# Slot scatters two at a time, attention filler over twelve steps, three banks for the shared down products, diagonals per token tile

## The edit

Four things are changed. The 64 scatters of the token list, issued before in one piece after the copy of step 298, are now issued two behind each of the copies 30 to 61 (steps 184 to 370). The 16 filler matmuls of 16 attention steps lie in twelve steps and no longer in ten; the second projection of a block is taken out of PSUM one step after its block's end, and `qk` waits at each block of queries for the projections that it needs, where before it waited at each pair of heads for all eight. The shared down products of the first three groups alternate between PSUM banks 0, 1 and 2 (0 and 1 are those of the hidden items), where before all used bank 2. The diagonals of a token tile are made three tiles ahead of their use, where before all 64 were made first, and they lie elsewhere in SBUF.

```diff
-    dg = [bv_(129 + t if t < 12 else 133 + t, 512) for t in range(NT)]
+    dg = [bv_(145 + t if t < 12 else 117 + t, 512) for t in range(NT)]
...
             for n in range(10 * hp - 10, 10 * hp) if hp else ():
                 e.wait_ge(a_ex, 4 + 6 * n)
                 pack(n)
-            if hp == 5:
-
-                e.wait_ge(d_dsp, 1)
-                e.wait_ge(li_st, 16)
-                e.wait_ge(jp_ld, 32)
-                for n in range(64):
-                    e.indirect_dma_start(out=list_d.ap(), out_offset=bass.IndirectOffsetOnAxis(ap=slotk[:, n:n + 1], axis=0),
-                                         in_=tokid[:, n % 16:n % 16 + 1], in_offset=None).then_inc(tl_st, 16)
+                if n == 30:
+                    e.wait_ge(d_dsp, 1)
+                    e.wait_ge(li_st, 16)
+                    e.wait_ge(jp_ld, 32)
+                if 30 <= n < 62:
+                    for m in range(2 * (n - 30), 2 * (n - 30) + 2):
+                        e.indirect_dma_start(out=list_d.ap(), out_offset=bass.IndirectOffsetOnAxis(ap=slotk[:, m:m + 1], axis=0),
+                                             in_=tokid[:, m % 16:m % 16 + 1], in_offset=None).then_inc(tl_st, 16)
...
-            if s % 64 == 0:
-                e.wait_ge(d_kq, 8 * (hp + 1))
+            if s % 16 == 0:
+
+                e.wait_ge(d_kq, 8 * hp + 5 + qb)
...
-                    if q == 4 or q == 9:
-                        fill = kq(hp + 1, 2 * (w % 4) + q // 9)
-                    if 4 <= q < 14:
-                        for _ in range(2 if (q - 4) % 5 < 3 else 1):
+                    if q == 4 or q == 10:
+                        fill = kq(hp + 1, 2 * (w % 4) + q // 10)
+                    if q >= 4:
+                        for _ in range(2 if (q - 4) % 3 == 1 else 1):
                             next(fill)
...
+                e.wait_ge(d_sd, 32 * G)
...
-                e.wait_ge(d_hs, 16 * G + 4 * (t // 4) + 4)
-                e.wait_ge(d_sd, n)
+                e.wait_ge(d_hs, 16 * G + 16)
+                if n >= 3:
+                    e.wait_ge(d_sd, n - 2)
                 for k in range(4):
-                    m = e.matmul(bank(2), hid[:, k, t * 128:(t + 1) * 128], wds[G % 2][:, k, hf * 512:(hf + 1) * 512],
+                    m = e.matmul(bank(n % 3), hid[:, k, t * 128:(t + 1) * 128], wds[G % 2][:, k, hf * 512:(hf + 1) * 512],
...
-            e.wait_ge(d_dg, 1)
+            e.wait_ge(d_dg, t + 1)
...
-            if hp + 1 < NP and s % 16 in (9, 14):
-                kq_ev(hp + 1, 2 * ((s % 64) // 16) + s % 16 // 14)
+            if s >= 16 and s % 16 == 0 and (s - 1) // 64 + 1 < NP:
+                kq_ev((s - 1) // 64 + 1, 2 * (((s - 1) % 64) // 16) + 1)
+            if hp + 1 < NP and s % 16 == 10:
+                kq_ev(hp + 1, 2 * ((s % 64) // 16))
...
-                e.tensor_add(ys, ys, bank(2)).then_inc(d_sd, 1)
+                e.tensor_add(ys, ys, bank(n % 3)).then_inc(d_sd, 1)
...
+        def diag(t):
+            for k in range(4):
+                i = e.tensor_scalar(dg[t][:, k * 128:(k + 1) * 128], ident_bf[:], wk[:, k * 16 + t:k * 16 + t + 1], None, ALU.mult)
+            i.then_inc(d_dg, 1)
...
+        for t in range(3):
+            diag(t)
         for t in range(NT):
-            for k in range(4):
-                i = e.tensor_scalar(dg[t][:, k * 128:(k + 1) * 128], ident_bf[:], wk[:, k * 16 + t:k * 16 + t + 1], None, ALU.mult)
-        i.then_inc(d_dg, 1)
-        for t in range(NT):
+            if t + 3 < NT:
+                diag(t + 3)
             if t < 6:
                 shared(SH + 2 + t)
```

## The computation

```python
xn = layernorm(x)
# attention
scores = q @ k.T / 8 + rel_emb[h, i - j + T - 1]
att = softmax(scores) @ v
# mixture of experts: 16 experts of 256 hidden, 4 for each token
topk_idx, w, _ = _route(xn, router_w, correction_bias)
routed = sum over the 4 chosen e of w * (silu(xn @ gate_w[e]) * (xn @ up_w[e])) @ down_w[e]
# shared expert with 2048 hidden
shared = (silu(xn @ shared_gate_w.T) * (xn @ shared_up_w.T)) @ shared_down_w.T
out = x + att + shared + routed
```

## The kernel as it stood

| what | value |
|---|---|
| time, median of 3 runs | 2149.13 us (2123.01 to 2155.5) |
| the profiled execution | 2128.99 us, span 2127.4 us on core 3 |
| spans of the eight cores | 2092.0 to 2127.4 us |
| TensorE matmul busy | 1766.8 us (83%) |
| VectorE, ScalarE, GpSimd busy | 1037.3, 1017.5, 466.7 us |
| mean granted TensorE clock, core 3 | 0.932 |
| the 64 scatters of the token list on GpSimd (L485) | 63.0 us busy, first one at 971.35 us |

### Its profile

One profiled execution on the slowest core, in us unless ns is written; L12 is line 12 of the kernel. 1 busy time (PEld: TensorE's weight loads), 2 busy tenths in 40 slices (PEclk: granted clock), 3 DMA queues, 4 the chain that ended last, 5 costly groups with the idle time before them and its releaser, 6 DMA issues.

```text
span 2127.4 us, 32631 instructions; the slowest of 8 cores (2092.0 to 2127.4 us)
## 1 busy us (share of the span) xinstructions
PE 1766.8 (83%) x10330; PEld 828.4 (39%) x10330; DVE 1037.3 (49%) x1940; ACT 1017.5 (48%) x1296; POOL 466.7 (22%) x466
## 2 busy tenths in 40 slices
PE   3799988887998999994169998997899789979696
PEld 1344444544432222331013223664465446535332
DVE  5462277765547877773047776223322332233331
ACT  3445456653267888883058887432233223313200
POOL 3311122221000011105601011551122112211254
PEclk9899999998999999997579999998999999999998
DMA  7222523255078566561166822656466646766367
GB/s 195 62 53 44 93 70 90 85 115 119 1 180 138 107 119 103 96 118 31 3 101 86 122 66 85 213 204 211 152 216 207 205 162 208 229 177 184 124 193 221
DMA packets 103184, 275.84 MB, mean 130 GB/s; under 512 B 40816, under 2 KB 41200, under 8 KB 96880
## 3 DMA queue, kind: packets, MB, share of 16 engines
q0 software_dynamic: 57568, 174.39, 37.5%
q1 hardware_dynamic: 45456, 99.39, 14.3%
HBM read 282.70 MB, written 83.58 MB: 172 GB/s over the span
## 4 chain that ended last, share of the span: by engine, by line
PE 66%; DVE 9%; issue 8%; DMA 7%; ACT 5%; another core or an unknown queue 3%; POOL 1%; DVEq 0%; SPq 0%; ACTq 0%; POOLq 0%
PE ps L903 10%; PE ps L793 9%; PE ps L878 7%; PE ps L574 5%; PE ps L779 5%; PE ps L912 5%; ACT arena L1156 5%; PE ps L765 5%; PE ps L889 4%; PE ps L551 3%; PE ps L677 3%; DMA arena<-wall_d,small 2%; DVE arena L1577 2%; PE ps L819 2%
## 5 line engine op out<-in xcount | busy, mean ns | idle before, releaser
L1156 ACT ACTIVATE arena<-ps 128x1024 bf16<-128x1024 f32 x512 | 508.4, 1027 | 200.3 <-PE ps L779 94.2
L1548 DVE TENSOR_TENSOR arena<-arena 128x1024 bf16<-128x1024 bf16 x512 | 344.9, 687 | 219.3 <-ACT arena L1156 142.9
L793 PE MATMUL ps<-arena 128*65 128x512 bf16 x1024 | 328.5, 404 | 24.5 <-DVE arena L1548 24.2
L779 PE MATMUL ps<-arena 64*128 64x512 bf16 x1024 | 206.0, 398 | 109.3 <-issue 80.0
L903 PE MATMUL ps<-arena 128*128 128x512 bf16 x1024 | 231.1, 379 | 0.0
L878 PE MATMUL ps<-arena 128*128 128x256 bf16 x1504 | 178.3, 278 | 7.3 <-DMA arena<-wall_d,small 5.4
L500 POOL DMA_INDIRECT arena<-xn_d,small x94 | 89.7, 954 | 426.4 <-PE ps L867 369.6
L779 PEld LDWEIGHTS ps<-arena 64*128 64x128 bf16 x1024 | 50.6, 93 | 323.2 <-issue 321.6
L1050 ACT CAST arena<-ps 128x512 bf16<-128x512 f32 x94 | 55.1, 586 | 243.1 <-PE ps L889 240.0
L878 PEld LDWEIGHTS ps<-arena 128*128 128x128 bf16 x1504 | 150.3, 100 | 41.3 <-issue 14.6
L765 PE MATMUL ps<-arena 128*128 128x512 bf16 x512 | 160.5, 388 | 5.6 <-DVE arena L1372 3.4
(11 more groups left out here) (183 smaller groups left out, 2314.6 us busy)
## 6 DMA issues: line engine op xcount, KB each, us to landing
wall_d<-wall POOLq DMA_DIRECT2D x72, 512.0 KB, 6.0
os_d<-arena SPq DMA_DIRECT2D x47, 512.0 KB, 3.1
arena<-x SPq DMA_DIRECT2D x32, 512.0 KB, 4.4
arena<-erel_d SPq DMA_DIRECT2D x16, 992.0 KB, 8.3
arena<-wall_d SPq DMA_DIRECT2D x24, 512.0 KB, 6.3
x_d<-arena SPq DMA_DIRECT2D x16, 512.0 KB, 2.6
arena<-x_d SPq DMA_DIRECT2D x16, 512.0 KB, 13.0
y<-arena SPq DMA_DIRECT2D x16, 512.0 KB
```

Of the source, the lines that this page charges most:

```text
L779: k = e.matmul(bank(2 * (s % 2) + h2), kb_[hp % 2][r, kc * 128:(kc + 1) * 128], qb_[hp % 2][r, qb * 512:(qb + 1) * 512], start=True, stop= ...
L793: k = e.matmul(bank(4 + 2 * (w % 2) + h2)[0:65], v1[:, kc, hd * VW:hd * VW + 65], attn[s % 4][:, h2 * 512:(h2 + 1) * 512], start=(kc == 0) ...
L1156: e.activation(attn[s % 4], ps[:, (s % 2) * 1024:(s % 2) * 1024 + 1024], AF.Exp).then_inc(a_ex, 1)
L1548: e.tensor_tensor(av_, av_, est[hp % 2][:, :, f0:f0 + 512], ALU.mult).then_inc(d_bm, 1)
```

## Expected

TensorE or what feeds it was taken to bound every changed stage; minus 80, 50, 9 and 20 us sum to minus 159, giving about 1990 from 2149 or 1968 from 2127; chosen 1978 us, range 1940 to 2040.

## On the chip

Faster: a run takes 7.7% less time than it did.

The changed kernel takes 1974.99 us (median of 4 runs, 1967.98 to 1995.07) where the kernel before takes 2137.44 us (median of 4, 2123.01 to 2155.5). That is 162 us less by the medians; the ratio is 0.9228, 95% interval 0.9123 to 0.9333, so 7.7% less.

The account below looks back on a forecast made before the run.

Parts of the forecast that it names:

- scatters two behind each copy: Attention stretch with the scatters: some 90 us lost, 10 us kept as the remaining price, so minus 80 us.
- three banks for the shared down products: Shared down products: 65 waits of 64.2 us nearly all hidden, some taken back by late expert weights, minus 50 us.
- diagonals per token tile: Before the final sums: the 15.3 us delay falls to about a fifth, gathers may end later, minus 9 us.
- filler and its waits: Attention: the 14.9 us of waits at head pairs go, a more even filler gives perhaps 6 more, minus 20 us.
- two bases: Starting times for the sum of minus 159 us: 2149 us, giving about 1990, and the profiled 2127, giving 1968.
- long steps without a visible reason: Attention: scatters however spaced cause the long steps, each pair stopping the engines 3 us or more beside a copy.
- the way to the other side: Spaced scatters win nothing and weight gathers bound the experts: 20 to 30 us left, about 2115 us; within 2%, chance 0.05.
- instruction fetches held up by small packets: Scatter stretch: ScalarE's 12.47 us wait for one activation, read as instruction fetches queued behind the scatters' small packets.

## Review

### Why the prediction was right

It said 1978 us, and 1975 us was measured. Of the four terms of its sum two had the right size and two did not.

| term | predicted | measured, stage (attention or experts) on the median core | and on the time |
|---|---|---|---|
| scatters two behind each copy | 80 us | 39 us | 51 us |
| three banks for the shared down products | 50 us | 69 us | 104 us or more |
| diagonals per token tile | 9 us | 10 us | |
| filler and its waits | 20 us | 21 to 27 us | |

The main cause of the measured outcome is the PSUM banks: with the down products of the shared expert put back into one bank alone, the expert stage grew from 630.6 to 699.6 us, and the kernel took 2076.7 us at the fastest and 2092.7 us in the median in place of 1975.0 us. The second is the scatters: with them alone put back into one piece it took 2026.2 us.

That the total came within 3 us is luck in good part. By the stages the scatters gave 41 us less than predicted and the banks 19 us more; by the time, 29 us less and at least 54 us more. The parts measured on the time add up to more than the whole, so they aren't shares of it. The forecast was also a value chosen between two bases, 1990 us from the median of before and 1968 us from its profiled execution.

**The scatters, 80 us predicted.** The step was: about 90 us are lost in the burst, and two scatters behind each copy drain before the engines run dry, at a remaining price of 10 us. The loss was real: TensorE was busy 47 of 140 us there. (Those 47 us are at a lower clock than the stretch that they were set against. By count, 187 matmuls at a pace of 839 in 180 us are 40 us of work, so that core lost 100 us.) Over all cores the attention takes 594 us without any scatter, 670 us with the burst and 631 us with two behind each copy. So the burst cost 76 us on the median core and the spaced scatters still cost 38 us, not 10 us: 23 us on the median of cores 0 to 3, 66 us on the slowest core. That remaining price is the term that was most mis-sized. What the prediction feared for it, long steps without a visible reason, isn't there: TensorE's waits for nothing visible before the scores are 1.1 us or less on every core. It is the k and q weights of the next head pair, which go through the same GpSimd queue, that land late. One k load, issued at 904 us on core 5, held TensorE until 967 us, at a share of busy DMA engines of 1.00 where it had been 0.65. With these loads issued 36 steps earlier and nothing else changed, that wait went on four cores, fell to 14 to 24 us on the other four, and the kernel took 1955.6 us, a gain in time that isn't clear of noise. The prediction did see that a stream of scatters keeps the DMA engines busy beside the copies, but only as the way to the other side, and gave it nearly no weight. The Trainium skill, on the page "DMA: Bandwidth & Descriptors", section "Queues, rings and completion order", says that each DMA engine goes round-robin between the queues that have work, and, of the queues fed by SyncE and ScalarE, that descriptors are taken in ring order. The trace agrees with the first as far as it goes: the weight loads lie in the scatters' queue and took up to 69.7 us (a Wq load) from issue to landing on core 5, while the relative-term loads of 992 KB in SyncE's queue were slowed less, from a median of 10.4 us before to 24.4 us. That GpSimd's queue keeps ring order no run here shows by itself.

**How the burst cost what it did.** The prediction read it as instruction fetches held up by small packets, from core 3 alone. On four of the eight cores of that same execution nothing like this is seen: they ran on for the first part of the burst and then waited once, 66 to 74 us, for the Wk load that stands behind the 64 scatters in GpSimd's program. With the scatters moved behind that load in the kernel before, that wait went, the cores of one die still made attention steps of 5 to 18 us (once 26 us), where a step takes little over 1 us otherwise, and the kernel took 2130 us beside 2125 us. So they are two effects. What makes the long steps is not shown, and the trace speaks against the fetch. Here are the queues' packets on core 3 of before in the burst, and then on core 5 of the other die in the same 65 us (packets, MB, share of the DMA engines):

```profile
q0 software_dynamic: 1664, 0.03, 1.9%
```

```profile
q1 hardware_dynamic: 288, 2.03, 36.3%
q0 software_dynamic: 1605, 0.57, 18.4%
q8 instruction: 2, 0.03, 0.6%
q14 instruction: 3, 0.02, 0.5%
```

Five long steps of core 3 came to their end in that stretch, and the trace has no packet of an instruction queue (q8, q14) in it. The other three cores of its die have one to three. So the landing of such a packet didn't end each wait, as far as the trace records them, and the cause stays open.

**The banks, 50 us predicted.** The step was: the waits are 64.2 us, nearly all go, and late expert weights take some back. The second half is right, they took about 19 us. The first half counted only what the profile books as idle. An item (four matmuls into one bank) that waited for the bank started 1.96 us after the one ahead of it, and with three banks 0.86 us; 65 times 1.10 us are 72 us. Less 19 us for the weights that would be 53 us, and 69 us were measured between the kernels with one and three banks. Core 0 shows the whole of its 72 us: the 67.8 us of waits for the bank are gone, the waits for expert weights are 16 us longer, and the 384 matmuls of these items are busy for 87.8 and not 108.2 us, while TensorE's other work in that stage sums to the same. Of these 20 us about 10 are the lost overlap of items. The rest are matmuls that ran slower; the granted clock of the stage is 0.96 with one bank and 0.98 with three, which fits but wasn't isolated.

**The diagonals, 9 us, and the filler, 20 us.** Before, TensorE waited 8.1 to 15.6 us for all 64 diagonals; with the banks put back but the diagonals made per tile, the stage that ends at that wait took 699.6 and not 709.7 us, 10 us less. No run put the diagonals back alone, and the cores of one execution differ by more than that, so the 10 us rest mainly on the waits that are gone. The seven waits at the head pairs, 14.9 us together, are gone too, and the attention without its waits for Wk fell from 609 to 619 us (the four cores of before without the long steps) to 585 to 598 us with the new filler and the scatters in one piece. With the old filler put back alone it was 21 to 27 us longer than in the changed kernel.

### What to carry to other kernels

Where one engine fills a single buffer that another empties, price an item by its start-to-start time with and without the wait, not by the booked wait: here 1.10 us an item and not 0.94 us. Small indirect DMAs cost in the queue behind them; spacing them out keeps the engines going, but whatever the next stage needs through the same queue must be issued earlier by the new time to landing. And look at all cores before naming a mechanism: the same burst was a crawl on one die and one long wait on the other.

### What the runs showed of the hardware that was not expected

During a burst of 64 scatters of 128 four-byte entries, the four cores of one die crawl, with attention steps of 5 to 21 us (once 26 us), while the four of the other die run on until they need a load that stands behind the scatters. In three profiled executions it was once cores 0 to 3 and twice cores 4 to 7 that crawled. On some crawling cores the DMA engines are nearly idle at the same time (core 3 before):

```profile
985.00:1050.00 65.00, 8.88 (x22) 1.91 (x22) 4.81 (x7) 5.12 (x5) 50.96 (x53) 0.50 0.02 0
```

On others they are not: over the twelve cores that crawled, the DMA share in these 65 us is 0.02 to 0.61. A DMA share of 0.02 at a pace of one step in 12 us doesn't fit with queues full of small packets, and it stays unexplained. TensorE's granted clock, at 0.50 in this stretch, is at its lower level; before the burst, busy 171 of 180 us, it had 0.98.
